# A fused attention and MLP layer: both norms' last pass on ScalarE, a 16-bit sum of sizes, and new step orders

### What is the reference?

```python
def _layernorm(x, axis=-1, eps=1e-05):
    m = jnp.mean(x, axis=axis, keepdims=True)
    v = jnp.var(x, axis=axis, keepdims=True)
    return (x - m) / jnp.sqrt(v + eps)
...
        q = (x @ Wq).reshape(B, L, H, hd).transpose(0, 2, 1, 3)
        k = (x @ Wk).reshape(B, L, 1, hd).transpose(0, 2, 1, 3)
        v = (x @ Wv).reshape(B, L, 1, hd).transpose(0, 2, 1, 3)
        q = apply_rope(q, ROPE_DIMS)
        k = apply_rope(k, ROPE_DIMS)
        i = jnp.arange(L)[:, None]
        j = jnp.arange(L)[None, :]
        allowed = (i - j >= 0) & (i - j < WINDOW)
        mask = jnp.where(allowed, 0.0, NEG_INF).astype(x.dtype)
        scores = jnp.einsum('bhqd,bkd->bhqk', q, k[:, 0]) * scale
        scores = scores + mask[None, None]
        attn = jax.nn.softmax(scores, axis=-1)
        out = jnp.einsum('bhqk,bkd->bhqd', attn, v[:, 0])
        out = out.transpose(0, 2, 1, 3).reshape(B, L, D)
        return out @ Wo + bo
...
            wq = w.astype(jnp.float8_e4m3fn).astype(x.dtype)
            y = jnp.einsum('bsi,io->bso', x, wq)
            return y * scale
        gate = jax.nn.silu(_quantized_matmul(x, gate_w, gate_scale))
        up = _quantized_matmul(x, up_w, up_scale)
        fuse = gate * up
        return _quantized_matmul(fuse, down_w, down_scale)
...
    x = _layernorm(x + _L0_attn_ref(x, L0_attn_Wq, L0_attn_Wk, L0_attn_Wv, L0_attn_Wo, L0_attn_bo), axis=-1)
    x = _layernorm(x + _L0_ffn_ref(x, L0_ffn_gate_w, L0_ffn_up_w, L0_ffn_down_w, L0_ffn_gate_scale, L0_ffn_up_scale, L0_ffn_down_scale), axis=-1)
```

### Which lines change?

Each norm's last pass becomes a ScalarE instruction with a scale and a bias per token: the inverse root, and minus the mean times it, which GpSimd works out with one more operation. The sum of the values' sizes is turned into a 16-bit number by a new ScalarE step, and its product over the partitions becomes a 16-bit step of its own, `KB`. The lists of all engines are written anew, and the last four iterations get a list of their own (`LAST`) in place of the repeated one. The diff is cut; left out are most of the lists and some declarations.

```diff
@@ -86,86 +86,148 @@
 
 FIRST = {
...
     "vector": """
-        XT.0:0 SW.0:0 SW.1:0 XT.1:0 SW.2:0 WE.0:0 SW.3:0 WA.0:0 Q.0:0 IN:0 WE.1:0 Q.1:0 WA.1:0 WE.2:0 WA.2:0 SW.4:0
-        WE.3:0 WE.4:0 KV:0 WA.3:0 WA.4:0 WE.5:0 KH:0 VB:0 WA.5:0 WE.6:0 WE.7:0 WA.6:0 S.0.0:0 WA.7:0 S.0.1:0 R.0.0:0
-        S.0.2:0 WE.8:0 WE.9:0 PT.0.0:0 S.0.3:0 WA.8:0 WE.10:0 WA.9:0 WE.11:0 S.1.0:0 R.0.1:0 XT.0:1 PM.0.0:0 S.1.1:0
...
+        XT.0:0 SW.0:0 SW.1:0 SW.2:0 XT.1:0 SW.3:0 WE.0:0 WA.0:0 IN:0 Q.0:0 WE.1:0 WE.2:0 WE.3:0 WA.1:0 KV:0 Q.1:0
+        WA.2:0 WE.4:0 WA.3:0 WE.5:0 KH:0 WE.6:0 WA.4:0 VB:0 WA.5:0 WA.6:0 SW.4:0 S.0.0:0 S.0.1:0 WE.7:0 R.0.0:0
+        S.0.2:0 WA.7:0 R.0.1:0 S.0.3:0 WE.8:0 R.0.2:0 PT.0.0:0 XT.0:1 S.1.0:0 PM.0.0:0 WE.9:0 WA.8:0 S.1.1:0 PT.0.1:0
...
 }
 RAMP = 3
 
 ORDER = {
     "tensor": """
-        U.7:3 WO.0:2 G.8:3 PT.1.0:2 DN.4:3 U.8:3 PT.1.1:2 G.9:3 U.9:3 PT.1.2:2 DN.5:3 DN.6:3 PT.1.3:2 G.10:3 U.10:3
...
+        U.7:3 WO.0:2 KB:1 G.8:3 PT.1.0:2 DN.4:3 U.8:3 PT.1.1:2 DN.5:3 G.9:3 PT.1.2:2 DN.6:3 U.9:3 PT.1.3:2 G.10:3
...
     "scalar": """
-        A1.11:3 X1T.0:2 B.10:3 S.0.2:1 B.11:3 X1T.1:2 S.0.3:1 E.0.1:1 E.0.2:1 A1.0:2 PT.0.0:1 S.1.0:1 B.0:2 XT.0:0
-        A1.1:2 A1.2:2 E.0.3:1 B.1:2 S.1.1:1 A1.3:2 B.2:2 XT.1:0 PT.0.1:1 A1.4:2 E.1.0:1 S.1.2:1 VH:1 B.3:2 B.4:2
-        PT.0.2:1 A1.5:2 KE:0 S.1.3:1 E.1.1:1 PT.0.3:1 E.1.2:1 QH.0:0 A1.6:2 O2.0:1 QH.1:0 B.5:2 B.6:2 A1.7:2 E.1.3:1
-        PT.1.0:1 KH:0 KV:0 PT.1.1:1 B.7:2 A1.8:2 A1.9:2 PT.1.2:1 PT.1.3:1 B.8:2 B.9:2 A1.10:2 KT:0 O2.1:1 S.0.0:0
-        E.0.0:0 S.0.1:0
+        E.0.0:1 A1.11:3 VH:1 S.0.1:1 B.10:3 X1T.0:2 LN2.1:2 S.0.2:1 B.11:3 X1T.1:2 S.0.3:1 E.0.1:1 A1.0:2 E.0.2:1
+        S.1.0:1 B.0:2 PT.0.0:1 A1.1:2 A1.2:2 XT.0:0 B.1:2 E.0.3:1 A1.3:2 S.1.1:1 A1.4:2 PT.0.1:1 YN.0:3 B.2:2 XT.1:0
+        S.1.2:1 B.3:2 PT.0.2:1 S.1.3:1 A1.5:2 KE:0 YN.1:3 A1.6:2 PT.0.3:1 E.1.0:1 B.4:2 B.5:2 KH:0 KV:0 QH.0:0 E.1.1:1
+        O2.0:1 E.1.2:1 QH.1:0 B.6:2 E.1.3:1 A1.7:2 PT.1.0:1 A1.8:2 PT.1.1:1 B.7:2 PT.1.2:1 PT.1.3:1 A1.9:2 LN2.0:1
+        A1.10:2 KT:0 B.8:2 O2.1:1 B.9:2 S.0.0:0
     """,
     "vector": """
-        VB:1 O3.1:2 S.0.0:1 A1.10:3 LN2.0:2 A2.10:3 LN1.1:2 R.0.0:1 LNS.1:2 S.0.1:1 A1.11:3 LN2.1:2 A2.11:3 S.0.2:1
-        X1T.0:2 X1T.1:2 S.0.3:1 Y.0:3 Y.1:3 YA.0:3 A1.0:2 R.0.1:1 PT.0.0:1 A2.0:2 R.0.2:1 S.1.0:1 A1.1:2 YA.1:3 A2.1:2
-        A1.2:2 YS.0:3 XT.0:0 A2.2:2 YS.1:3 A1.3:2 S.1.1:1 A2.3:2 A1.4:2 YN.0:3 XT.1:0 YN.1:3 R.0.3:1 PT.0.1:1 A2.4:2
-        S.1.2:1 PT.0.2:1 PM.0.0:1 S.1.3:1 A1.5:2 VL:1 PM.0.1:1 PT.0.3:1 PM.0.2:1 Q.0:0 PM.0.3:1 A2.5:2 KV:0 R.1.0:1
-        O3.0:1 Q.1:0 R.1.1:1 A1.6:2 A2.6:2 LN1.0:1 A1.7:2 LNS.0:1 R.1.2:1 PT.1.0:1 A2.7:2 PM.1.0:1 KH:0 PT.1.1:1
-        A1.8:2 R.1.3:1 PM.1.1:1 PT.1.2:1 A2.8:2 A1.9:2 PM.1.2:1 PT.1.3:1 A2.9:2 PM.1.3:1
+        A2.9:3 VB:1 O3.1:2 A1.10:3 S.0.0:1 A2.10:3 LN1.1:2 LNS.1:2 A1.11:3 R.0.0:1 S.0.1:1 X1T.0:2 A2.11:3 S.0.2:1
+        X1T.1:2 Y.0:3 S.0.3:1 YA.0:3 A1.0:2 Y.1:3 R.0.1:1 A2.0:2 VL:1 S.1.0:1 A1.1:2 PT.0.0:1 A2.1:2 A1.2:2 XT.0:0
+        R.0.2:1 A2.2:2 YS.0:3 YA.1:3 A1.3:2 YS.1:3 A1.4:2 A2.3:2 S.1.1:1 PT.0.1:1 XT.1:0 S.1.2:1 A2.4:2 PT.0.2:1
+        R.0.3:1 S.1.3:1 A1.5:2 A2.5:2 KV:0 PM.0.0:1 PM.0.1:1 Q.0:0 PM.0.2:1 PT.0.3:1 A1.6:2 PM.0.3:1 A2.6:2 R.1.0:1
+        O3.0:1 R.1.1:1 Q.1:0 R.1.2:1 KH:0 LN1.0:1 A1.7:2 A2.7:2 PT.1.0:1 PM.1.0:1 A1.8:2 PT.1.1:1 R.1.3:1 A2.8:2
+        LNS.0:1 PT.1.2:1 PM.1.1:1 PM.1.2:1 PT.1.3:1 A1.9:2 PM.1.3:1
     """,
...
+}
+
+LAST = {
+    "tensor": """
...
+        DN.4:15 G.8:15 U.8:15 G.9:15 DN.5:15 U.9:15 G.10:15 U.10:15 DN.6:15 DN.7:15 G.11:15 U.11:15 DN.8:15 DN.9:15
+        DN.10:15 DN.11:15
+    """,
+    "scalar": """
...
+        B.7:15 B.8:15 A1.9:15 A1.10:15 YN.0:14 YN.1:14 B.9:15 B.10:15 A1.11:15 B.11:15 YN.0:15 YN.1:15
...
+        Y.0:15 Y.1:15 YA.0:15 YA.1:15 YS.0:15 YS.1:15
...
+        QP.0:14 QP.1:14 QS:14 LD:15 ST:12 LR:14 QP.0:15 QP.1:15 QS:15 ST:13 LR:15 ST:14 ST:15
...
...
+        v_sum, v_weigh, v_floor = sb("v_sum", [P, 1]), sb("v_weigh", [P, 2], BF16), sb("v_floor", [P, 2])
+        v_size = sb("v_size", [P, 1], BF16)
         v_bits, v_bound, v_scale = sb("v_bits", [P, 2], I32), sb("v_bound", [P, 2, 2]), sb("v_scale", [P, 1])
         prob_of = [sb(f"prob{a}", [P, H, P]) for a in range(TILES)]
...
+        low1, low2 = sb("low1", [P, TILES]), sb("low2", [P, TILES])
...
-        v_summed = signal("v_summed")
+        v_added, v_summed, size_full = signal("v_added"), signal("v_summed"), signal("size_full")
...
+        root_own = signal("root_own", 4)
+        root2_own = signal("root2_own", 4)
 
...
-            for n in range(RAMP, GROUPS + AGES - 1):
+            for n in range(RAMP, GROUPS - 1):
                 peeled(n)
+            for group, s in steps_of(LAST[name]):
+                step(s, (None, group))
 
         def chunk_src(k):
...
+                elif what == "KB":
+                    wait(pe, v_summed, g, 1)
+                    wait(pe, q_turned, g, 2)
+                    nc.tensor.matmul(bank_a[:, TILES * P:TILES * P + 2], v_size[:].broadcast_to([P, P]), v_weigh[:], start=True,
+                                     stop=True).then_inc(size_full[0], 1)
                 elif what == "KT":
                     wait(pe, k_split, g, 1)
                     wait(pe, q_turned, g, 2)
-                    wait(pe, v_summed, g, 1)
-                    nc.tensor.matmul(bank_a[:, TILES * P:TILES * P + 2], v_sum[:].broadcast_to([P, P]), v_weigh[:], start=True,
-                                     stop=True)
                     for a in range(TILES):
                         last = nc.tensor.transpose(bank_a[:, a * P:(a + 1) * P],
                                                    k_part[:, a, :, :].rearrange("p u n -> p (u n)"), ident[:])
...
                 elif what == "KV":
                     wait(act, kv_read, g, 1)
                     nc.scalar.activation(v_pair[:].rearrange("p k a n -> p (k a) n"), v_f, ACT.Abs, scale=V_PART,
-                                         accum_out=v_sum[:]).then_inc(v_summed[0], 1)
+                                         accum_out=v_sum[:]).then_inc(v_added[0], 1)
+                    wait(act, v_added, g, 1)
+                    nc.scalar.activation(v_size[:], v_sum[:], ACT.Copy).then_inc(v_summed[0], 1)
...
+                elif what in ("LN2", "YN"):
+                    a, = args
+                    y = x1[:, par, a, :]
+                    ready, root, low, done = ((rstd_done, rstd, low1, x1_done) if what == "LN2" else
+                                              (rstd2_done, rstd2, low2, y_done))
+                    wait(act, ready, g, a + 1)
+                    nc.scalar.activation(y, y, ACT.Identity, bias=low[:, a:a + 1], scale=root[:, a:a + 1]).then_inc(done[0], 1)
...
                 elif what == "VB":
 
                     wait(dve, kt_copied, g, 1)
+                    wait(dve, size_full, g, 1)
...
-                elif what == "LN2":
-                    a, = args
-                    y = x1[:, par, a, :]
-                    wait(dve, rstd_done, g, a + 1)
-                    wait(dve, var_done, g, a + 1)
-                    nc.vector.tensor_scalar(y, y, mean_var[:, a, 0:1], rstd[:, a:a + 1], ALU.subtract,
-                                            ALU.mult).then_inc(x1_done[0], 1)
...
-                elif what == "YN":
-                    a, = args
-                    y = x1[:, par, a, :]
-                    wait(dve, rstd2_done, g, a + 1)
-                    wait(dve, var2_done, g, a + 1)
-                    nc.vector.tensor_scalar(y, y, mean_var2[:, a, 0:1], rstd2[:, a:a + 1], ALU.subtract,
-                                            ALU.mult).then_inc(y_done[0], 1)
...
         @block.gpsimd
         def _(pool):
-            def inverse_root(var, r, g, own, at, done):
-
-                nc.gpsimd.tensor_tensor(r, var, eps[:], ALU.add).then_inc(own[0], 1)
-                wait(pool, own, g, at)
-                nc.gpsimd.tensor_tensor(r, r, minus_half[:], ALU.pow).then_inc(done[0], 1)
+            def inverse_root(stat, r, low, g, own, at, done):
+
+                nc.gpsimd.tensor_tensor(r, stat[:, 1:2], eps[:], ALU.add).then_inc(own[0], 1)
+                wait(pool, own, g, 2 * at - 1)
+                nc.gpsimd.tensor_tensor(r, r, minus_half[:], ALU.pow).then_inc(own[0], 1)
+                wait(pool, own, g, 2 * at)
+                nc.gpsimd.tensor_scalar(low, stat[:, 0:1], r, -1.0, ALU.mult, ALU.mult).then_inc(done[0], 1)
 
             def step(s, g):
...
                 elif what == "LNS":
                     a, = args
                     wait(pool, var_done, g, a + 1)
-                    inverse_root(mean_var[:, a, 1:2], rstd[:, a:a + 1], g, root_own, a + 1, rstd_done)
+                    inverse_root(mean_var[:, a, :], rstd[:, a:a + 1], low1[:, a:a + 1], g, root_own, a + 1, rstd_done)
...
                 elif what == "YS":
                     a, = args
                     wait(pool, var2_done, g, a + 1)
```

(33 more changed lines are left out.)

102 lines of the change are left out of this document (64 added, 38 removed).

### Where does the old version spend its time?

How to read it: one execution, slowest core, us unless ns; L and a number is a source line. 1 busy time by engine, 2 the same in 40 slices (tenths; PEclk the granted TensorE clock), 3 DMA queues, 4 the chain that set the end, 5 groups by cost and what they waited for, 6 DMA issues and landing times.

```text
span 1028.7 us, 21214 instructions
## 1 busy us (share of the span) xinstructions
PE 958.0 (93%) x7305; PEld 793.8 (77%) x7305; DVE 824.3 (80%) x1704; ACT 627.4 (61%) x1937; POOL 447.9 (44%) x576
## 2 busy tenths in 40 slices
...
GB/s 194 243 108 191 119 73 120 43 161 26 161 18 133 70 79 124 43 161 26 161 19 127 76 74 129 42 162 27 157 21 124 80 69 135 42 124 33 11 22 20
DMA packets 80154, 96.35 MB, mean 94 GB/s; under 512 B 9240, under 2 KB 60848, under 8 KB 75952
## 3 DMA queue, kind: packets, MB, share of 16 engines
...
...
## 4 chain that ended last, share of the span: by engine, by line
PE 86%; DVE 7%; issue 2%; ACT 2%; POOL 1%; DMA 1%; ACTq 0%; DVEq 0%; POOLq 0%
PE down L747 17%; PE gu L733 16%; PE gu L734 15%; PE pair L658 6%; PE turned L671 5%; PE turned L699 4%; PE turned L569 3%; PE pair L633 3%; PE pair L634 3%; PE turned L571 3%; PE pair L635 3%; PE turned L570 3%; PE turned L719 1%; PE turned L589 1%; DVE grid L890 1%
## 5 line engine op out<-in xcount | busy, mean ns | idle before, releaser
L827 ACT ACTIVATE prob<-prob,top 128x128 f32<-128x128 f32 x512 | 198.0, 391 | 23.3 <-DVE top L982 23.3
L1132 POOL TENSOR_TENSOR hid_lo<-mlp_tmp,hid_hi 128x256 fp32r<-128x256 f32 x192 | 141.4, 740 | 156.4 <-ACT hid_hi L860 156.2
L1123 POOL TENSOR_TENSOR prob<-prob,recip 128x512 f32<-128x512 f32 x128 | 139.9, 1099 | 127.3 <-DVE recip L987 127.0
L733 PE MATMUL gu<-x1t_hi,gate_q 128*128 128x256 f16 x768 | 180.5, 275 | 4.9 <-DVE mlp_tmp L1047 2.7
L733 PE MATMUL gu<-x1t_hi,up_q 128*128 128x256 f16 x768 | 179.9, 275 | 0.0
L734 PE MATMUL gu<-x1t_lo,gate_q 128*128 128x256 f16 x768 | 179.6, 274 | 0.0
L734 PE MATMUL gu<-x1t_lo,up_q 128*128 128x256 f16 x768 | 179.5, 274 | 0.0
L747 PE MATMUL down<-down_q,hid_hi 128*128 128x512 f32 x384 | 157.4, 410 | 0.0
L747 PE MATMUL down<-down_q,hid_lo 128*128 128x512 f32 x384 | 151.2, 394 | 0.0
L854 ACT ACTIVATE mlp_tmp<-gu,half_g 128x256 f32<-128x256 f32 x192 | 89.5, 467 | 60.4 <-PE gu L734 60.4
L834 ACT ACTIVATE pt<-turned 128x512 f16<-128x512 f32 x128 | 76.3, 596 | 79.0 <-PE turned L671 79.0
...
## 6 DMA issues: line engine op xcount, KB each, us to landing
...
```

What stands on the lines that cost most here:

```text
L733: nc.tensor.matmul(gu[:, i % 2, u, :], w[:, i, c, :], x1t_hi[:, c, :], start=(c == 0), stop=False)
L827: last = nc.scalar.activation(prob_of[a][:, h, :], prob_of[a][:, h, :], ACT.Exp, bias=top[:, h:h + 1], accum_out=total_of[a][:, h:h + 1])
L1123: nc.gpsimd.tensor_tensor(p4, p4, recip_of[a][:, HQ * r:HQ * r + HQ].unsqueeze(2) .broadcast_to([P, HQ, P]), ALU.mult).then_inc(normalised ...
L1132: nc.gpsimd.tensor_tensor(hid_lo[:, i % HID, :], hid_t[:, i % 2, :], hid_hi[:, i % HID, :].bitcast(F32), ALU.subtract).then_inc(hid_split[ ...
```

### How fast was the old version?

| | before |
| --- | --- |
| median of 3 runs | 1031.13 us |
| the profiled execution | 1030.49 us |
| its span | 1028.7 us |
| mean granted TensorE clock | 0.969 |
| TensorE busy | 958.0 us, 93% |
| VectorE busy | 824.3 us, 80% |
| ScalarE busy | 627.4 us, 61% |
| GpSimd busy | 447.9 us, 44% |
| share of TensorE in the chain that ended last | 86% |

### Faster or slower?

New time over old: 1.0062, so slower.

The changed kernel takes 1037.05 us (median of 5 runs, 1036.49 to 1037.72); the kernel before took 1031.13 us in the median on the same chip. The ratio is 1.0062, with a 95% interval of 1.0049 to 1.0076: 0.6% slower. One of the five executions of the kernel before took 1618.9 us and does not enter the ratio.

What follows compares the result with a forecast made beforehand. TensorE was taken to bound the kernel; terms of -3 - 2 - 3 - 3 + 0.5 = -10.5 us gave about 1020.5 us. The prediction was 1020 us, with 1009 to 1029 holding it 8 times in 10.

Steps and rivals of the forecast that it cites:

- keys turned earlier: At the start, VectorE does the keys ahead of the queries' second half, shortening TensorE's wait of up to 11.7 us: 3 us less.
- the pass on ScalarE buys nothing in the middle: Between start and last groups, moving the norm's last pass off VectorE frees an engine nobody waits for: no gain by itself.
- The 16-bit sum, 3 us: In each of 16 groups, one 16-bit pass replaces the size product's two 32-bit passes of 0.31 us: about 3 us less.
- The start, 5 us: From 120 to 180 us, norm passes taken from VectorE save about 2 us; at the start, earlier keys save 3 us.
- The end, 3 us for a list of its own: In 900 to 960 us, an order made for the last groups recovers TensorE idle time and clock: about 3 us less.
- The tail, 0.5 us more: After the last matmul, one more small GpSimd operation, another hand-over and a ScalarE pass: about 0.5 us more.
- The strongest way to the other side: ScalarE does the norm behind exponentials and copies; TensorE loses about 1 us in each of 16 groups, gains halved: about 1041 us.

### Why was the prediction wrong?

**The main cause.** The new lists of steps lose more than the two other parts of the change gain, and the step of the prediction that failed is that I had them gain: 3 us for keys turned earlier, 3 us for an order of its own at the end, and nothing lost in the middle. With the same arithmetic (both norm passes on ScalarE, the 16-bit sum) in the lists of the kernel before, and two of the norm's passes in slots where ScalarE was idle, the kernel took 0.9986 of the time before (interval 0.9975 to 0.9997); in the new lists it takes 1.0062 (1.0049 to 1.0076). In the two profiled executions, whose spans are 1035.9 and 1025.3 us, the 10.6 us lie at the start (group 2's normed rows 3.8 us later), in the repeated list (0.23 us in each of ten groups, 2.3 us) and at the end (4.5 us). That is a split of single executions; the medians put the whole nearer 8 us. What is shown is the cost of the new lists as a whole, the slots of the norm's passes in them included; which part of them costs how much rests on the marks and traces of single executions.

**That the pass on ScalarE buys nothing in the middle: right.** I had argued that VectorE is not what TensorE waits for there. With the norm pass alone moved to ScalarE, in slots where ScalarE was idle, the ratio is 1.0002 (0.9992 to 1.0012) and a group takes 57.97 us, as before.

**The 16-bit sum, 3 us: right in kind, too large.** Alone it gains 1.9 us (ratio 0.9982). TensorE's step from the start of the product to the start of the next step fell from 0.24 to 0.04 us in most groups, which in 16 groups is 3.3 us, but a group became only 0.13 us shorter (57.84 against 57.96). The rest does not show as idle time of TensorE (0.2 us in ten groups before and after): the steps of the output product have become 0.07 us a group longer, and why is open.

**The start, 5 us: wrong, and the term that missed most.** I had counted 2 us for the load taken from VectorE and 3 us for the keys, which the new first list does earlier. VectorE's load was lowered without any gain: with the norm pass alone moved, in slots where ScalarE was idle, group 2 is not earlier but 1.1 us later than before (231.4 against 230.3 us). The keys did get ready earlier, and another wait took their place. TensorE's timeline, first of the kernel before (line 644 turns the keys, line 658 is the first score product), then of the changed kernel (lines 712 and 726): start, length, engine, line, operation, idle time before and for whom.

```profile
38.10 0.67 PE L644 MATMUL pair<-ident,k_part 128*128 128x128 f32 x2
39.48 1.19 PE L658 MATMUL pair<-k_stack,q_stack 128*128 128x256 f32 x4 [0.71 <-DVE v_bits L942]
```

```profile
32.35 0.69 PE L712 MATMUL pair<-ident,k_part 128*128 128x128 f32 x2 [0.66 <-DVE k_part L1033]
39.81 1.19 PE L726 MATMUL pair<-k_stack,q_stack 128*128 128x256 f32 x4 [6.77 <-DMA q_stack<-q_bounce]
```

The keys are turned 5.8 us earlier, and the scores start 0.3 us later, because the queries' way through memory now ends last. Behind that the new first list brings TensorE further waits: 7.9 us in six pieces, up to group 2's normed rows, in which transposes of probabilities wait for VectorE's evictions, 3.9 us for the masked probabilities, 3.2 us for the first residual sum and 3.1 us for the second tile's norm on ScalarE. Others shrink, and in sum TensorE idles 61.7 us up to that point, 58.8 with the same arithmetic in the old lists, at a mean granted clock of 0.89 in both: of the 3.8 us about 2.9 are idle time. How much of the late start is the first list's and how much the way the repeated list takes over is not settled: with the old first list and the new repeated one group 2 comes at 233.2 us, with both new at 235.1, and the times of these two kernels do not differ beyond their intervals.

**The repeated list.** I took it as neutral. Against the same work in the old list a group takes 58.03 us instead of 57.80, and the difference is idle time of TensorE. Here is the stretch of ten groups from the eviction of group 2's first normed rows to that of group 12's, first in the old lists, then in the changed kernel: stretch and its length, then busy time and number of instructions of TensorE's matmuls, TensorE's weight loads, VectorE, ScalarE and GpSimd, then TensorE's granted clock, the DMA share and GB/s.

```profile
231.28:809.29 578.01, 577.78 (x4531) 482.88 (x4530) 461.37 (x971) 400.21 (x1232) 271.76 (x370) 1.00 0.34 91
```

```profile
235.06:815.41 580.35, 577.66 (x4531) 475.21 (x4530) 476.04 (x971) 403.58 (x1232) 281.58 (x370) 1.00 0.34 90
```

TensorE is busy as long for as many matmuls, and idles 2.7 us instead of 0.2. By the starts of its steps over four groups, with the time up to the next step, the down products take 11.91 us a group instead of 11.45, the scores 4.49 instead of 4.31, the products of probabilities and values 3.05 instead of 2.96; the transposes and the products that make keys, values and queries give back 0.5 us together. The groups of TensorE's instructions between 180 and 900 us show where the idle time is, and the down products, first in the old lists, then in the changed kernel: line, operation, tiles, shapes, count, busy us, mean ns, idle us before and for whom most of it.

```profile
L752 PE MATMUL down<-down_q,hid_hi 128*128 128x512 f32 x296 | 120.4, 407 | 0.0
...
L676 PE MATMUL turned<-ident,prob 128*128 128x128 f32 x400 | 60.3, 273 | 0.0
L572 PE MATMUL turned<-wo_hi,o_hi 128*128 128x512 f32 x96 | 40.3, 420 | 0.3
```

```profile
L815 PE MATMUL down<-down_q,hid_hi 128*128 128x512 f32 x295 | 124.4, 422 | 0.0
...
L739 PE MATMUL turned<-ident,prob 128*128 128x128 f32 x400 | 60.3, 273 | 2.2 <-DVE pt L1070 0.6
L635 PE MATMUL turned<-wo_hi,o_hi 128*128 128x512 f32 x96 | 40.2, 419 | 1.4
```

Two short idle times a group have appeared (2.2 and 1.4 us over some 12 groups), ahead of transposes of probabilities and of the output product. The down products, which stood in 9 runs in the old list and stand in 12 in the new one, are also longer in one of their halves, by 15 ns in the mean: in one group 8 of 48 take about 0.48 us against the usual 0.39, where in the old list 4 did. As TensorE's busy time in sum is the same, other steps make up for that. That the finer interleaving does this was read from the traces and not tried by itself.

**The end, 3 us for a list of its own: wrong.** I had expected an order made for the last groups to win back idle time and clock. TensorE's clock was 1.00 in 900 to 960 us, where it had been 0.96, but that cannot be put down to the list: it was 1.00 there too with the same arithmetic in the old lists, and with the old first list and the new repeated list used to the end. And time was lost. From the eviction of group 12's first normed rows to the last matmul, first with the same arithmetic, the old first list and the new repeated list used to the end, then in the changed kernel (columns as above):

```profile
813.46:1020.30 206.84, 201.64 (x1542) 163.05 (x1540) 151.24 (x309) 128.03 (x379) 93.37 (x128) 1.00 0.20 54
```

```profile
815.41:1025.90 210.49, 204.38 (x1542) 164.26 (x1540) 150.64 (x309) 126.36 (x379) 91.01 (x128) 1.00 0.20 53
```

For the same number of matmuls the list of its own takes 3.7 us longer, 0.9 of them idle time of TensorE (6.1 against 5.2 us). With the new first list too, and only the list of its own taken out, the profiled execution took 218.3 us from that eviction to the end of the span, and 220.5 with it. The times of these two kernels, 1.0044 and 1.0062, overlap in their intervals.

**The tail, 0.5 us more: right, if a little small.** From the start of the last scaling of the down product (1025.91 us) to the end of the span is 10.0 us, and it was 9.2 us before (1019.45 to 1028.7): 0.8 us more. The pass takes 0.81 us on ScalarE and 0.55 on VectorE, and GpSimd's third operation 0.27. The Trainium skill, on the page "ScalarE: Activation LUTs", section "What ACT_TABLE_LOAD costs", gives 186 ns and 0.833 ns an element, and about 93 ns more for each operand that is a pointer to one value per partition; an estimate from it for 512 elements with scale and bias as such operands is 799 ns, and the traces agree with their 0.80 to 0.82 us.

**The strongest way to the other side: the right engine, the wrong victim.** I had named ScalarE's order, expected the norm to come late behind other work, and put 1041 us on it (its terms, 16 us lost and half of the gains, add up to about 1042). With the pass alone moved to ScalarE, in two badly chosen slots, the kernel took 1042.55 us, 12 us more; the loss was in what stood behind the pass, evictions that TensorE waits for through VectorE, and moving two steps took all of it away (1029.86 us). The Trainium skill says on the page "PSUM — Partial Sum Buffer", section "Engine vs sequencer instructions", that ScalarE's queue is strictly first in, first out; the traces agree, as the eviction behind the pass started 0.65 us later relative to the one before it than it did without the pass (2.83 against 2.18 us).
